# Gate and up of the routed experts over two token blocks: eight block products per expert against seven

## What was changed

For each routed expert, gate and up over the two channel chunks form a 2 by 2 arrangement of 128 by 128 weight blocks, and the two channel chunks of two token blocks a 2 by 2 arrangement of inputs. The eight block products become seven, in the Winograd form of Strassen's scheme, with sums of weights and sums of inputs as operands and sums of the products behind them. The shared pair keeps its form. Of the seven weight operands per expert three are as before (gate of chunk 0, gate of chunk 1, up of chunk 1) and four are sums. GpSimd makes the sums for 16 pairs during attention, splits them and stores them to DRAM; they are loaded for each pair (2 loads of 512 KB). GpSimd and ScalarE make the sums of the inputs once, near routing. Products accumulate in banks 0 to 5; the first product is copied from bank 0 and 1 into bank 2 and 3 by ScalarE, and others are kept in SBUF and added by VectorE. Down projections use banks 6 and 7 alone. Silu, weighted and hidden tiles have two sets, one for each block of the two. The load of the first half of the output weights now waits until all sums are stored.

```diff
+SUMS_AFTER = {1: (0, 1, 2), 2: (3, 4, 5), 3: (6, 7), 4: (8, 9), 5: (10, 11), 6: (12, 13), 7: (14, 15)}
...
+RAW_E = 3 * D
+G0, G1, U1, DOWN, SUMS, SLOTS = 0, 1, 2, 3, 5, 9
...
+SUM_COLS = 2 * 4 * P
...
+            def load_sum_inputs(j):
+                if j >= 2:
+                    sp.wait_ge(s_sum_stored[j % 2], 32 * (j // 2))
+                sp.dma_start(sum_in[j % 2].rearrange("p (e n) -> p e n", e=2),
+                             w_ffn[j + 1].rearrange("p (e n) -> p e n", e=2)[:, :, 0:4 * P]
+                             ).then_inc(s_sum_in[j % 2], 16)
+            def store_sums(j):
+                sp.wait_ge(s_sum_hi, j + 1)
+                sp.dma_start(sum_dram[2 * j], sum_in[j % 2]).then_inc(s_sum_stored[j % 2], 16)
+                sp.wait_ge(s_sum_lo, j + 1)
+                sp.dma_start(sum_dram[2 * j + 1], sum_out[j % 2]).then_inc(s_sum_stored[j % 2], 16)
+            def sums_after(c):
+                for j in SUMS_AFTER[c]:
+                    store_sums(j)
+                    if j + 2 < PAIRS - 1:
+                        load_sum_inputs(j + 2)
+            load_sum_inputs(0)
+            load_sum_inputs(1)
+            for c in range(1, CH):
+                if 2 <= c + 1 < CH:
+                    sp.wait_ge(s_chunk_split, 2 * c)
+                    sp.dma_start(raw[:, ((c + 1) % 2) * CHUNK_COLS:((c + 1) % 2 + 1) * CHUNK_COLS],
+                                 w_qkvg[c + 1]).then_inc(s_chunk_in[(c + 1) % 2], 16)
+                sums_after(c)
+            for k in range(2):
+                sp.wait_ge(s_sum_stored[k], 32 * (PAIRS // 2))
             sp.dma_start(raw[:, 2 * CHUNK_COLS:3 * CHUNK_COLS], w_o[0]).then_inc(s_wo_in, 16)
...
+            def load_sums(p, w):
+                for part, ops in enumerate((ops_hi[w], ops_lo[w])):
+                    sp.dma_start(slots(ops.bitcast(F32), SUMS, 4),
+                                 sum_dram[bass.ds(2 * (p - 1) + part, 1)].rearrange("a p (e n) -> p (a e) n", e=2)
+                                 ).then_inc(s_sums_in[w], 16)
+            load_sums(1, 1)
...
+            def pair_ahead(p, w):
+                comb_ahead(p, range(1))
+                if isinstance(p, int) and p == 1:
+                    sp.wait_ge(s_y_ready, BLOCKS)
+                load_sums(p + 1, 1 - w)
+                comb_ahead(p, range(1, 2))
+                load_weights(p, w)
+                comb_ahead(p, range(2, BLOCKS))
...
-            def expert_up(p, b, n, w, first=False, between=None):
-                if isinstance(p, int) and p == 0:
+            def shared_up(b, first=False):
...
+            def hidden_down(n, t, first_bank, weights):
                 for e in range(2):
                     pe.wait_ge(s_hid_hi, 2 * n + e + 1)
                     pe.wait_ge(s_hid_lo, 2 * n + e + 1)
                     for m in range(KD):
+                        wh, wl = weights(e, m)
...
+            def expert_down(p, b, w):
+                def weights(e, m):
+                    cols = slice(e * OPS_E + (DOWN + m) * P, e * OPS_E + (DOWN + m + 1) * P)
+                    return ops_hi[w][:, cols], ops_lo[w][:, cols]
+                n = BLOCKS * p + b
+                pe.wait_ge(s_dsplit_lo, p)
+                pe.wait_ge(s_added, n)
+                hidden_down(n, b % 2, 6, weights)
...
+            def half_pair(p, half, w, downs, first=False):
+                t0, t1 = 2 * half, 2 * half + 1
+                n0 = BLOCKS * p + t0
+                done = 4 * (p - 1) + 2 * half
+                if half == 0:
+                    pe.wait_ge(s_wsplit_lo, 2 * p)
+                    pe.wait_ge(s_sums_in[w], 16 * p + 16 * w)
...
+                    pe.wait_ge(s_xsum_hi, 4 * (half + 1))
+                    pe.wait_ge(s_xsum_lo, 4 * (half + 1))
+                def product(dst, e, slot, x, start=False):
+                    cols = slice(e * OPS_E + slot * P, e * OPS_E + (slot + 1) * P)
+                    wh, wl = ops_hi[w][:, cols], ops_lo[w][:, cols]
+                    pe.matmul(dst[:, 0:BT], wl, x[0], start=start, stop=True, skip_group_check=True)
+                    pe.matmul(dst[:, 0:BT], wh, x[0], start=False, stop=True, skip_group_check=True)
+                    return pe.matmul(dst[:, 0:BT], wh, x[1], start=False, stop=True, skip_group_check=True)
+                x00, x01, x11 = [[xn_at(part, k, b) for part in range(2)] for k, b in ((0, t0), (1, t0), (1, t1))]
+                x_sum = [[sum_at(part, half, i) for part in range(2)] for i in range(4)]
+                for e in range(2):
+                    if not first:
+                        pe.wait_ge(s_silu_done, 2 * n0 - 3 + e)
+                    elif e == 0:
+                        pe.wait_ge(s_silu_done, 2 * n0 - 1)
+                    else:
+                        pe.wait_ge(s_hidden_done, 2 * n0 - 1)
+                    product(bank[e], e, G0, x00, start=True).then_inc(s_first, 1)
+                for e in range(2):
+                    if first:
+                        pe.wait_ge(s_added, BLOCKS - 1)
+                    else:
+                        pe.wait_ge(s_hid_lo, 2 * n0 - 3 + e)
+                    product(bank[4 + e], e, SUMS, x_sum[0], start=True).then_inc(s_fifth, 1)
+                for e in range(2):
+                    pe.wait_ge(s_first_kept, done + e + 1)
+                    product(bank[2 + e], e, SUMS + 1, x_sum[1]).then_inc(s_sum2, 1)
+                for e in range(2):
+                    product(bank[e], e, G1, x01).then_inc(s_g_ready, 1)
+                downs[0]()
+                for e in range(2):
+                    pe.wait_ge(s_sum2_kept, done + e + 1)
+                    product(bank[2 + e], e, SUMS + 2, x_sum[2]).then_inc(s_sum3, 1)
+                for e in range(2):
+                    pe.wait_ge(s_fifth_kept, done + e + 1)
+                    product(bank[4 + e], e, U1, x_sum[3]).then_inc(s_cross, 1)
+                for e in range(2):
+                    pe.wait_ge(s_up_second, done + e + 1)
+                    product(bank[2 + e], e, SUMS + 3, x11).then_inc(s_g_ready, 1)
+                downs[1]()
...
+            def pair_products(p, w, first=False):
+                def down(q, b, v):
+                    return lambda: expert_down(q, b, v)
+                if first:
...
+                    half_pair(p, 0, w, [lambda: shared_down(BLOCKS - 1), turn_second_half], first=True)
+                    half_pair(p, 1, w, [down_after_turn, down(p, 1, w)])
+                else:
+                    half_pair(p, 0, w, [down(p - 1, 2, 1 - w), down(p - 1, 3, 1 - w)])
...
+            def add_down(b, n, first_bank=6, again=True):
                 dve.wait_ge(s_y_ready, n + 1)
                 if again:
                     dve.wait_ge(s_added, n - BLOCKS + 1)
                 for m in range(KD):
-                    ins = dve.tensor_tensor(acc(b, m), bank[4 + 2 * (b % 2) + m][:, 0:BT], acc(b, m), ALU.add)
+                    ins = dve.tensor_tensor(acc(b, m), bank[first_bank + m][:, 0:BT], acc(b, m), ALU.add)
                 ins.then_inc(s_added, 1)
...
+            def first_hidden(done, n, e):
+                dve.wait_ge(s_weighted_done, 2 * (n - BLOCKS) + e + 1)
+                dve.wait_ge(s_up_first, done + e + 1)
+                dve.tensor_tensor(bank[4 + e][:, 0:BT], bank[4 + e][:, 0:BT], weighted[0][e],
+                                  ALU.mult).then_inc(s_hidden_done, 1)
+            def second_hidden(n, e):
+                dve.wait_ge(s_weighted_done, 2 * (n - BLOCKS) + e + 1)
+                dve.wait_ge(s_hid_lo, 2 * n - 3 + e)
+                dve.wait_ge(s_up_second, n - BLOCKS + e)
+                dve.tensor_tensor(hidden[1][e], up_second[e], weighted[1][e], ALU.mult).then_inc(s_hidden_done, 1)
+            def low_parts(n, t, source):
+                for e in range(2):
+                    dve.wait_ge(s_hid_hi, 2 * n + e + 1)
+                    dve.tensor_tensor(hid_at(t, e, 1), source[e][:, 0:BT], hid_at(t, e, 0).bitcast(F32),
+                                      ALU.subtract).then_inc(s_hid_lo, 1)
+            def second_ups(done, n):
+                for e in range(2):
+                    dve.wait_ge(s_sum3, done + e + 1)
+                    dve.wait_ge(s_fifth_kept, done + e + 1)
+                    dve.wait_ge(s_hidden_done, 2 * n - 1 + e)
+                    dve.tensor_tensor(up_second[e], bank[2 + e][:, 0:BT], fifth[e],
+                                      ALU.add).then_inc(s_up_second, 1)
+            def first_up(done, e):
+                dve.wait_ge(s_cross, done + e + 1)
+                dve.wait_ge(s_sum2_kept, done + e + 1)
+                dve.tensor_tensor(bank[4 + e][:, 0:BT], bank[4 + e][:, 0:BT], up_first[e],
+                                  ALU.add).then_inc(s_up_first, 1)
+            def split_low(w, slot, count, raw_slot, hi_count, done):
+                hi = slots(ops_hi[w], slot, count)
+                dve.wait_ge(s_wsplit_hi, hi_count)
```

(189 more changed lines are left out.)

317 lines of the change are left out of this document (178 added, 139 removed).

## The program it belongs to

```python
E = 32; H = 256; I = 128          # 2 shared experts besides, of the same size
logits = h @ gate_w.T             # h: 1568 x 256
... # top 8 of 32 experts, in groups -> combine (1568 x 32)
g = silu(einsum('th,eih->tei', h, w_gate))
u = einsum('th,eih->tei', h, w_up)
routed = einsum('tei,ehi->th', g * u * combine[:, :, None], w_down)
shared = silu(h @ sh_gate.T) * (h @ sh_up.T) @ sh_down.T
```

## The kernel as it stood

| | |
|---|---|
| median of 3 runs | 793.4 us (793.07 to 794.28) |
| the profiled execution's own time | 792.4 us |
| its span in the trace | 790.6 us |
| TensorE matmuls busy | 765.0 us (97%), 5,960 of them |
| VectorE busy | 505.9 us (64%), 1,277 instructions |
| ScalarE busy | 295.2 us (37%), 569 instructions |
| GpSimd busy | 255.8 us (32%), 228 instructions |
| DMA | 52.37 MB, mean 66 GB/s |
| granted clock of TensorE | 0.993 |
| chain that ended last | TensorE 88%, VectorE 8% |

### Its profile

The page is one execution under the profiler, slowest core; times in us unless marked ns, Lnnn a source line. Parts: engine busy times, 40 slices in busy tenths (PEclk is TensorE's granted clock), DMA queues, the critical chain, the costliest instruction groups (busy, mean ns, idle before and its releaser), DMA issues.

```text
span 790.6 us, 16853 instructions
## 1 busy us (share of the span) xinstructions
PE 765.0 (97%) x5960; PEld 748.5 (95%) x5960; DVE 505.9 (64%) x1277; ACT 295.2 (37%) x569; POOL 255.8 (32%) x228
## 2 busy tenths in 40 slices
PE   6878999999999999998999999999999999999998
PEld 6868999999999999988999999999999999999997
DVE  6867777777778754599555555555555555555554
ACT  6544222222222236663433333333333333333332
POOL 5650220220242047534333333333333333333332
PEclk9989999999999999999999999999999999999999
DMA  7300010000003010002223323322332233222122
GB/s 258 143 27 2 28 28 1 27 27 0 0 0 108 2 41 1 1 1 87 67 102 101 90 73 101 101 101 65 104 105 107 61 105 101 101 90 71 62 62 102
DMA packets 25908, 52.37 MB, mean 66 GB/s; under 512 B 3344, under 2 KB 20624, under 8 KB 25872
## 3 DMA queue, kind: packets, MB, share of 16 engines
q1 hardware_dynamic: 25872, 51.90, 20.4%
HBM read 50.08 MB, written 1.81 MB: 66 GB/s over the span
## 4 chain that ended last, share of the span: by engine, by line
PE 88%; DVE 8%; ACT 1%; POOL 1%; issue 1%; DMA 1%; SPq 0%; DVEq 0%; ACTq 0%
PE bank L427 26%; PE bank L428 25%; PE bank L429 25%; PE bank L531 4%; PE bank L559 3%; PE bank L536 3%; PE bank L518 2%; DVE moving_parts L775 1%; DMA gated_heads<-in_w_tok 1%; PE bank L460 1%; DVE small L867 1%; POOL moving_parts L1433 1%; DVE router L1004 0%; DVE router L1016 0%; PE bank L468 0%
## 5 line engine op out<-in xcount | busy, mean ns | idle before, releaser
L1528 POOL TENSOR_TENSOR gated_heads<-gated_heads 128x392 f32<-128x392 f32 x128 | 132.3, 1034 | 274.8 <-ACT gated_heads L1349 273.9
L1102 DVE TENSOR_TENSOR gated_heads<-bank,gated_heads 128x392 f32<-128x392 f32 x136 | 76.7, 567 | 165.8 <-POOL gated_heads L1528 144.7
L427 PE MATMUL bank<-xn_hi,weights_even 128*128 128x392 f32 x416 | 147.1, 354 | 5.1 <-DVE gated_heads L1102 2.6
L428 PE MATMUL bank<-xn_hi,weights_even 128*128 128x392 f32 x416 | 143.5, 345 | 0.0
L429 PE MATMUL bank<-xn_lo,weights_even 128*128 128x392 f32 x416 | 142.7, 343 | 0.0
L427 PE MATMUL bank<-xn_hi,weights_odd 128*128 128x392 f32 x384 | 134.0, 349 | 0.0
L428 PE MATMUL bank<-xn_hi,weights_odd 128*128 128x392 f32 x384 | 130.8, 341 | 0.0
L429 PE MATMUL bank<-xn_lo,weights_odd 128*128 128x392 f32 x384 | 130.1, 339 | 0.0
L1349 ACT ACTIVATE gated_heads<-bank 128x392 f32<-128x392 f32 x136 | 67.5, 500 | 166.6 <-PE bank L429 166.5
L1354 ACT ACTIVATE moving_parts<-gated_heads 128x392 fp32r<-128x392 f32 x136 | 71.6, 529 | 98.2 <-DVE gated_heads L1102 98.2
L427 PEld LDWEIGHTS bank<-xn_hi,weights_even 128*128 128x128 f32 x416 | 79.3, 191 | 7.1 <-DVE gated_heads L1102 2.9
(11 more groups left out here) (154 smaller groups left out, 1384.9 us busy)
## 6 DMA issues: line engine op xcount, KB each, us to landing
gated_heads<-comb_dram SPq DMA_DIRECT2D x128, 196.0 KB, 3.3
weights_raw<-in_w_ffn SPq DMA_DIRECT2D x17, 768.0 KB, 5.7
weights_raw<-in_w_qkvg SPq DMA_DIRECT2D x8, 512.0 KB, 3.7
gated_heads<-in_patches SPq DMA_DIRECT2D x4, 588.0 KB, 6.5
gated_heads<-in_patches SPq DMA_DIRECT2D x4, 392.0 KB, 4.7
out_ch<-token_store SPq DMA_DIRECT2D x4, 392.0 KB, 2.3
weights_raw<-in_w_o SPq DMA_DIRECT2D x2, 512.0 KB, 5.7
gated_heads<-in_patches SPq DMA_DIRECT2D x4, 196.0 KB, 3.6
```

The source lines that it names most:

```text
L427: pe.matmul(dst, wl, xh, start=first, stop=False)
L428: pe.matmul(dst, wh, xh, start=False, stop=False)
L1102: dve.tensor_tensor(hidden[e], bank[2 * e + 1][:, 0:BT], silu_g[e] if shared else weighted[e], ALU.mult).then_inc(s_hidden_done, 1)
L1528: pool.tensor_tensor(weighted[e], silu_g[e], comb[b % 2][:, e * BT:(e + 1) * BT], ALU.mult).then_inc(s_weighted_done, 1)
```

## Forecast, written ahead of the run

TensorE was taken to bound the kernel where the change acts. From 793.4 us, 34.2 off for fewer matmuls, plus 3 lost in the halves and 3 at the first routed pair, gave 765.2; it said 764 us, between 757 and 778.

## Timing with the edit

The edit saved 2.7% of the run time.

The changed kernel took 772.32 us, the median of 4 runs (771.62 to 773.99), against 793.84 us before, the median of 4 runs beside it (793.07 to 795.86). The ratio is 0.9732, with a 95% interval of 0.972 to 0.9743: 21.5 us less, where the matmuls that fell away were priced at 34.2 us. The profiled execution took 771.74 us, with a span of 769.9 us and a mean granted clock of 0.99.

The account below looks back on a forecast made before the run.

Parts of the forecast that it names:

- the main term: In the expert stretch, 192 matmuls fewer at 0.178 us each give 34.2 us, all on the path.
- Its own sum: Whole kernel: 793.4 - 34.2 + 3 + 3 = 765.2 us.
- the last 1.2 us: Whole kernel: the terms came to 765.2 us, but the prediction said 764 us.
- VectorE at 85% and 3 us lost in the halves: Expert half pairs: VectorE, some 10 us of 11.8, is next after TensorE; 0 to 0.2 us lost per half.
- ScalarE, put at 8 us a half pair: Expert half pairs: 14 ScalarE operations at about 0.528 us, some 8 us with splits.
- 112 us of GpSimd hidden in attention: Attention: GpSimd's sums, 7.0 us a pair, 112 us in all, should hide because TensorE is full there.
- 3 us at the first routed pair: First routed pair: VectorE's routing and GpSimd's input sums in front of it may stall TensorE some 3 us.

## Afterwards

### Why the prediction was right, and which of its terms were off

The prediction was 764 us within 757 to 778, and 772.3 us was measured: the direction and the main term held, and 8 us were missed. Its own sum came to 765.2 us; the last 1.2 us were taken off without a reason.

**The main term.** It said that 192 matmuls fewer at 0.178 us would give 34.2 us, all on the path. That is the cause of the gain. With one product per expert and half pair issued twice, 192 matmuls more, the kernel took 806.2 us against 772.3: 33.9 us. TensorE was busy for 320.00 of 320.00 us in the expert stretch, at 0.178 us a matmul as before.

**VectorE at 85% and 3 us lost in the halves.** In the steady stretch nothing was lost. VectorE was busy for 237.6 of 320 us, 74%, or 8.7 us a half pair in place of the 10 foreseen. The term was made from the mean of one operation, 0.567 us, but in a row they overlap: two take 1.03 to 1.04 us, and pairs of them start 0.95 us apart in the timeline (506.37, 507.31, 508.26 us). ScalarE, put at 8 us a half pair, took 6.8.

**112 us of GpSimd hidden in attention.** That they hide held. With the sums of weights made for one pair only, 94 us less of GpSimd's time, the kernel took 772.0 us. The size was somewhat high: the sums of weights took 102 us, as an operation of 256 columns took 0.74 us and not 0.88. That GpSimd's busy time grew by 112.7 us in all is chance, as the sums of the inputs are in it.

**3 us at the first routed pair.** This is the step that failed. The prediction counted routing and input sums as work that stands in front of the pair, each at its own price. It did not ask what GpSimd's operations do to VectorE's while both run. Without the sums of the inputs the kernel took 765.8 us, 6.5 us less. With 8 of GpSimd's 16 operations put back, which nobody read or waited for, it took 773.1 us; with all 16, 771.9 us. Four scalings of 98 x 256 in VectorE's chain of norm and routing took 1.38 us without them and 3.97 us beside them (3.42 in the changed kernel). TensorE waited 2.9 us in the changed kernel for the norm that came late, and 2.5 us at the first routed pair against 1.3 without the sums. So about 4 of the 6.5 us are seen as waits in the traces. A wait can have a second price: in the run with 8 operations put back it was 3.5 us long, and the granted clock was 0.76 over the next 12 us, against 1.00 without the sums, so that TensorE ran a part of them at 1.2 GHz in place of 2.4. In the changed kernel's own trace the clock stayed at 1.00 in that stretch.

The Trainium skill, page "SBUF — State Buffer", section "SBUF: two separate sides", has a rule for this: VectorE and GpSimd share one pair of ports as "an exclusive lock, not a bandwidth split", taken by VectorE's operations in a two-port mode and, against a GpSimd operation that reads SBUF, by those with two SBUF inputs. The traces fit it in what was slowed and what was not: the scalings from SBUF to SBUF took 3.42 us against 1.38 in the changed kernel, while an addition that reads a bank took 1.29 us beside GpSimd as without it. The scalings have one SBUF input, so the rule reaches them only in the two-port mode, and no row shows the mode. A reciprocal from SBUF to SBUF kept its 1.75 us beside GpSimd, so not every such operation is slowed. It also fits that from 80 to 290 us, in attention, 89 us more of GpSimd's work left VectorE's busy time at 160.1 against 159.4 us, where its costliest operations read banks. The runs show that GpSimd's operations are what slowed VectorE; that they did so by way of the ports was not tested.

**The end.** The sum had no term for it. The change leaves banks 6 and 7 alone to down projections, and at the end three follow each other with no product between, so each of the last two waits for VectorE to empty the banks: 1.98 and 1.18 us. With the last two in banks 0 to 3, the kernel took 768.4 us, 3.9 us less.

**What is left.** 793.8 - 34 is 759.8 us; the measured time is 12.5 us above. 6.5 us go by the run without input sums and 3.9 us by the run with other banks at the end, if the two add; they were not run together. The traces show more places than the 2 us that this leaves, and no run tested them. Attention ended 1.95 us late. In the first routed pair TensorE waits 1.6 us for banks 6 and 7, and it does so without the sums too (1.5 us). Waits of 0.8 and 0.3 us there are new as well. And behind the wait of 2.5 us at the start of that pair the clock was 0.57 over 8 us, against 0.79 behind the like wait of 2.6 us before the change, a difference of about 1.8 us; without the sums it was 0.57 too.

The late end of attention goes with the clock. The traces of the changed kernel and of all six variants show it at 0.50 to 0.64 from 70 to 72 us, where the kernel before had 1.00. TensorE had been idle for 1.7 us until about 68 us in both kernels. GpSimd's sums of weights are not the cause: the first of them starts at 70.60 us in the changed kernel, when the clock had been at 0.50 for a microsecond. Why it fell there is open, and one trace of the kernel before is little to compare with. Over a whole run, though, the mean clock was 0.992 to 0.994 in every run of the kernel before beside the variants, and 0.986 to 0.990 in the four of the changed kernel.

### What to carry to other kernels

Where TensorE is full and nothing else is near its limit, matmuls taken away can be worth their whole issue interval, even when each costs operations elsewhere: here 34 of 34 us. The loss sat at the seams, where the steady order starts and ends, and has to be priced by itself: who waits for a bank when the loop's cover is gone, and which short chain is on the path there. Work "hidden" on GpSimd was free beside a VectorE that read banks (PSUM) and dear beside scalings and additions from SBUF to SBUF on the path: 94 us of the one cost nothing that could be seen, 8 us of the other cost some 6.

### What the runs showed of the hardware

- Eight GpSimd operations of 128 x 392, about 1 us each and awaited by nobody, brought 7.3 us in the medians. In the profiled runs about 1 us of the difference lay ahead of them and about 1.7 us in the clock at the very end. The direct part is VectorE's chain, 3.4 us later, and TensorE's wait of 3.5 us; behind it the clock was 0.76 over 12 us against 1.00.
- Four short operations of VectorE of 0.4 us each, issued among GpSimd operations of 1 us, took 3.97 us together: nearly one GpSimd operation for each. A bank-reading addition (1.29 us) and a reciprocal (1.75 us) kept their length beside GpSimd.
- The clock behind a wait was not the same from trace to trace: behind the same wait of 1.98 us at the end it fell in three traces (0.57 over 4 us in one) and stayed at 1.00 in three.
- A wait that the page calls "issue" was a bank not yet emptied, as the start of TensorE 0.1 us after the end of VectorE's addition showed. With other banks it was gone.
